# Cross attention of layer 0: its four projections as matmuls on quarters of the array

## The edit

Each projection becomes two matmuls of 64x64 by 512 columns, one for each slice, on a quarter of the array each; the zero blocks are no longer multiplied. Queries and keys are crossed: channels on partitions 0 to 63 come out on 64 to 127 and the other way round. Output and values stay straight. The scores see queries and keys crossed alike; the probabilities come out in crossed rows, and attending reads them at `(r + 2) % 4`. The waits are taken out of the projections and stand ahead of each pair. The output and the queries follow each other, as before, but both wait first. The keys move behind the first quarter of attending and stand directly ahead of the values. The weights in memory, the order of bank use and the other engines' programs are unchanged.

```diff
--- before.py
+++ after.py
@@ -1088,19 +1088,30 @@
             @block.tensor
             def _(pe):
 
+                def halves(out, j, src, crossed):
+
+                    for n in range(2):
+                        rows_at, to = 64 * n, 64 * (1 - n if crossed else n)
+                        part = slice(rows_at, rows_at + 64)
+                        mm = pe.matmul(out[to:to + 64], wts[part, j, part], src[part], start=True, stop=True, tile_position=(rows_at, to))
+                    return mm
+
                 def project_q(turn):
+                    halves(bank("q", turn), 0, xt[:, turn % XR, :], True).then_inc(q_done, 1)
+
+                def project_k(turn):
+                    halves(bank("k", turn), 1, ct[:, turn % CR, :], True).then_inc(k_done, 1)
+
+                def project_v(turn):
+                    halves(bank("v", turn), 2, ct[:, turn % CR, :], False).then_inc(v_done, 1)
+
+                def wait_for_q(turn):
                     pe.wait_ge(xt_in[turn % XR], 16 * ((turn + XR - 1) // XR))
                     wait_for_bank(pe, "q", turn)
-                    pe.matmul(bank("q", turn), wts[:, 0, :], xt[:, turn % XR, :], start=True, stop=True).then_inc(q_done, 1)
-
-                def project_k(turn):
+
+                def wait_for_k(turn):
                     pe.wait_ge(ct_in[turn % CR], 16 * ((turn + CR - 1) // CR))
                     wait_for_bank(pe, "k", turn)
-                    pe.matmul(bank("k", turn), wts[:, 1, :], ct[:, turn % CR, :], start=True, stop=True).then_inc(k_done, 1)
-
-                def project_v(turn):
-                    wait_for_bank(pe, "v", turn)
-                    pe.matmul(bank("v", turn), wts[:, 2, :], ct[:, turn % CR, :], start=True, stop=True).then_inc(v_done, 1)
 
                 def turn_v(turn):
 
@@ -1154,16 +1165,17 @@
                                 i = 2 * phase + b
                                 part, c, u = slice(32 * i, 32 * i + 32), n // 2, n % 2
                                 mm = pe.matmul(ps_o[32 * r:32 * r + 32, b, n, :, :].rearrange("p h a -> p (h a)"),
-                                               vT[part, turn % 2, u, c, 32 * r:32 * r + 32], pT[part, turn % 2, r, c, 64 * u:64 * u + 64],
+                                               vT[part, turn % 2, u, c, 32 * r:32 * r + 32], pT[part, turn % 2, (r + 2) % 4, c, 64 * u:64 * u + 64],
                                                start=True, stop=True, tile_position=(32 * i, 32 * r))
                     if half == 1:
                         mm.then_inc(o_done, 1)
 
-                def output(turn):
+                def wait_for_output(turn):
                     pe.wait_ge(o_step, 6 * turn)
                     wait_for_bank(pe, "y", turn)
-                    pe.matmul(bank("y", turn), wts[:, 3, :], o[:, :, :, :].rearrange("p i (c u) a -> p c i (u a)", u=2), start=True, stop=True
-                              ).then_inc(y_done, 1)
+
+                def output(turn):
+                    halves(bank("y", turn), 3, o[:, :, :, :].rearrange("p i (c u) a -> p c i (u a)", u=2), False).then_inc(y_done, 1)
 
                 pe.wait_ge(consts, N_CONST)
                 pe.wait_ge(tables, 1)
@@ -1171,15 +1183,23 @@
                     if real(t + 1):
                         scores(t + 1, 0)
                     if real(t - 2):
+                        wait_for_output(t - 2)
+                    if real(t + 2):
+                        wait_for_q(t + 2)
+                    if real(t - 2):
                         output(t - 2)
                     if real(t + 2):
                         project_q(t + 2)
                     if real(t + 1):
                         scores(t + 1, 1)
+                    if real(t - 1):
+                        attend(t - 1, 0, 0)
+                    if real(t + 2):
+                        wait_for_k(t + 2)
+                    if real(t):
+                        wait_for_bank(pe, "v", t)
                     if real(t + 2):
                         project_k(t + 2)
-                    if real(t - 1):
-                        attend(t - 1, 0, 0)
                     if real(t):
                         project_v(t)
                     if real(t - 1):
```

## What the kernel has to compute

```python
def _pointwise(W, b, t):
    return jnp.einsum('oc,bct->bot', W, t) + b[None, :, None]
q = _pointwise(Wq, bq, x)
k = _pointwise(Wk, bk, cond)
v = _pointwise(Wv, bv, cond)
k = jnp.pad(k, ((0, 0), (0, 0), (pad_left, pad_right)))
v = jnp.pad(v, ((0, 0), (0, 0), (pad_left, pad_right)))
idx = jnp.arange(T)[:, None] + jnp.arange(W)[None, :]       # W = 16
k_win = k[:, :, idx].reshape(B, H, hd, T, W)
v_win = v[:, :, idx].reshape(B, H, hd, T, W)
qh = q.reshape(B, H, hd, T)
dots = jnp.einsum('bhdt,bhdtw->bhtw', qh, k_win) * scale
attn = jax.nn.softmax(dots, axis=-1)
out = jnp.einsum('bhtw,bhdtw->bhdt', attn, v_win)
return _pointwise(Wo, bo, out.reshape(B, C, T))
```

## Where the time went without the edit

| | |
|---|---|
| median of 3 runs | 1396.74 us |
| the profiled execution's own time | 1399.96 us |
| its span, slowest core (core 1) | 1398.0 us |
| spans of the 8 cores | 1365.6 to 1398.0 us |
| TensorE (PE) busy | 1120.7 us, 80% |
| VectorE (DVE) busy | 1000.8 us, 72% |
| ScalarE (ACT) busy | 683.0 us, 49% |
| GpSimd (POOL) busy | 361.9 us, 26% |
| first to last projection of queries in this stage | 321.3 to 592.1 us |

### Profiler output for the unedited kernel

One profiled execution on the slowest core, in us unless ns is written; L12 is line 12 of the kernel. 1 busy time (PEld: TensorE's weight loads), 2 busy tenths in 40 slices (PEclk: granted clock), 3 DMA queues, 4 the chain that ended last, 5 costly groups with the idle time before them and its releaser, 6 DMA issues. The chain is left out here.

```text
span 1398.0 us, 33981 instructions; the slowest of 8 cores (1365.6 to 1398.0 us)
## 1 busy us (share of the span) xinstructions
PE 1120.7 (80%) x14794; PEld 674.0 (48%) x14794; DVE 1000.8 (72%) x1499; ACT 683.0 (49%) x986; POOL 361.9 (26%) x268
## 2 busy tenths in 40 slices
PE   3798899856989899884899999920489998599967
PEld 1565556533666666563444444400157664233455
DVE  3788888842688888865766489989537998668633
ACT  2466566532656656552222299879234543234311
POOL 0365555540222334332000032234000112101110
PEclk9899999975999999885899999965688887559789
DMA  5111111003012221101210022435464663211000
GB/s 140 45 40 47 47 47 54 19 29 104 22 58 69 64 67 49 34 19 47 61 31 8 4 100 100 143 127 174 93 200 120 161 194 109 80 29 37 1 1 15
DMA packets 54943, 97.42 MB, mean 70 GB/s; under 512 B 14380, under 2 KB 17548, under 8 KB 53420
## 3 DMA queue, kind: packets, MB, share of 16 engines
q1 hardware_dynamic: 54796, 95.26, 22.4%
HBM read 75.06 MB, written 20.19 MB: 68 GB/s over the span
## 5 line engine op out<-in xcount | busy, mean ns | idle before, releaser
L1556 PE MATMUL f0g_ps_w<-f0x_xqT,f0u_wgu 128*128 128x512 f16 (+1 forms) x1056 | 232.1, 380 | 5.3 <-ACT f0g_up L1602 4.0
L1556 PEld LDWEIGHTS f0g_ps_w<-f0x_xqT,f0u_wgu 128*128 128x128 f16 (+1 forms) x1056 | 105.5, 101 | 127.3 <-ACT f0g_up L1602 6.2
L1376 POOL TENSOR_TENSOR c_pr<-c_pr,c_rs 128x1024 f32<-128x1024 f32 x32 | 60.5, 1909 | 186.0 <-DVE c_rs L1310 186.0
L1237 ACT ACTIVATE c_pr<-c_dots 128x1024 f32<-128x1024 f32 x32 | 33.8, 1057 | 117.5 <-DVE c_dots L1300 117.5
L1808 POOL TENSOR_SCALAR f_inner<-f0g_gate_count,f0g_gate_par 128x512 f32<-128x512 uint16 (+1 forms) x44 | 33.7, 767 | 214.1 <-ACT f0g_gate_count L1592 214.1
L1129 PE MATMUL c_ps_s<-c_kp,c_q 32*64 32x32 f32 x4096 | 78.6, 232 | 12.2 <-issue 12.2
L1129 PEld LDWEIGHTS c_ps_s<-c_kp,c_q 32*64 32x64 f32 x4096 | 73.8, 150 | 28.6 <-issue 28.6
L569 PE MATMUL a_ps_qkv<-a_w_all,a_xT 128*128 128x512 f16 (+1 forms) x384 | 68.6, 337 | 13.4 <-DVE a_xT L57 13.4
L1296 DVE TENSOR_REDUCE c_mx<-c_ps_s 128x32 f32<-128x1024 f32 x32 | 39.2, 1225 | 54.8 <-PE c_ps_s L1129 54.8
L1581 ACT ACTIVATE f_inner<-f0g_ps_w 128x512 f32<-128x512 f32 (+1 forms) x44 | 26.2, 597 | 90.0 <-PE f0g_ps_w L1556 90.0
L1156 PEld LDWEIGHTS c_ps_o<-c_pT,c_vT 32*32 32x32 f32 x4096 | 45.2, 107 | 43.5 <-issue 35.0
(11 more groups left out here) (351 smaller groups left out, 2731.1 us busy)
## 6 DMA issues: line engine op xcount, KB each, us to landing
up_scratch<-f0g_up SPq DMA_DIRECT2D x40, 256.0 KB, 2.4
f0x_xqT<-up_scratch SPq DMA_DIRECT2D x10, 1024.0 KB, 5.0
h_stage<-in_latent_q SPq DMA_DIRECT2D x8, 1024.0 KB, 10.7
h_stage<-in_latent_o SPq DMA_DIRECT2D x8, 1024.0 KB, 10.4
c_ct<-in_ctx SPq DMA_DIRECT2D x18, 256.0 KB, 3.8
a_xt<-in_x SPq DMA_DIRECT2D x16, 256.0 KB, 3.6
x_after<-a_xn SPq DMA_DIRECT2D x16, 256.0 KB, 2.5
c_xt<-x_after SPq DMA_DIRECT2D x16, 256.0 KB, 2.9
```

The costliest lines, as they stand in the source:

```text
L1376: nc.gpsimd.tensor_tensor(part, part, per_row(rs, g).unsqueeze(2).broadcast_to([P, 2 * SLOTS, SPAN]), ALU.mult).then_inc(probs_ready, 1)
L1556: mm = pe.matmul(ps_w[0:r, bank, :], wgu[:, a, m, c, it * P:it * P + r], xqT[:, g, b, c, :], start=(c, a, b) == products[0], stop=(c, a, b ...
```

## Forecast, written ahead of the run

At full clock ScalarE's copy of the queries was taken to hold the values, at half clock TensorE. From 1396.7 us, less 1 (full clock), less 9 (half clock), plus 4 (idle time's clock cost): about 1391 us, range 1373 to 1413.

## Timing with the edit

Change in run time: +0.76%.

The kernel became slower: 1410.32 us median (1394.32 to 1431.08, 20 runs) against 1400.08 us for the kernel before in the same comparison (1386.13 to 1482.01, 20 runs). The ratio is 1.0076, with a 95% interval of 1.0042 to 1.011; the median differs by 10.2 us. The profiled execution has a span of 1408.8 us on its slowest core.

What follows compares the result with a forecast made beforehand.

Steps and rivals of the forecast that it cites:

- Four quarters run in the time of one projection: Cross attention of layer 0: four quarter matmuls overlap, saving some 2.1 us of TensorE work per turn, 34 us in all.
- A turn at full clock gains nothing: ScalarE's copy of the queries, not TensorE's queue, holds the values: 0.1 us gained per full-clock turn, 12 turns about 1 us.
- At half clock the removed work counts: In half-clock stretches TensorE is late, so hidden projections save 15 us at most; 9 us taken, as ScalarE's chain eats part.
- The new idle time costs 4 us through the clock: With 2 us more TensorE idle per turn, more of the stage may run at 1.2 GHz; 4 us charged.
- The way to the other side: The strongest case for a slower kernel, about 1412 us; slower by over 0.2% was given a chance of 0.36.
- half clock in every turn: The new idle gap in front of the keys brings TensorE to half clock in every turn: about 1412 us.
- quarters that follow each other: Quarters do not overlap, so keys and values take 1.1 us more behind ScalarE's release in each of 16 turns: about 1412 us.
- the rivals: Explanations set in the experiments against less work lowering the clock: the new order with earlier waits, and the quarters as such.
- Quarters as such: Experiments' rival 2: four quarters at once themselves lower TensorE's clock; with work put back, 0.76 stays and 1415 us or more.
- The order: Experiments' rival 1: the new order and earlier waits cost the time; with work put back, 1407 us or more.

## Afterwards

### Why the prediction was wrong

It forecast 1391 us, faster, and the kernel was slower by a ratio of 1.0076 (1410.32 us). That 1410 lies inside the stated range of 1373 to 1413 is owed to the width of the range; the terms behind it add up to a gain. The main cause: TensorE's granted clock in this stage fell from 0.85 to 0.75, because TensorE had less to do and waited more. A turn spent 9.06 us at 1.2 GHz instead of 3.79, and this cost more than the quarters saved. That less work is enough for it is shown by a run that only left half of the columns of queries and output out of the kernel before, with full-array matmuls, old order and old waits. With 0.85 us less of matmul work per turn the stage's clock fell from 0.85 to 0.79, and the stage took 332.6 us instead of 327.0. The change took out 1.9 us: 0.754 and 335.1 us.

**Four quarters run in the time of one projection: right.** Output and queries, on four quarters, were over in 1.08 us at full clock, where each alone took 1.1 and the two 1.98. The work saved per turn is 1.9 us, a little less than the 2.1 forecast.

**A turn at full clock gains nothing, since ScalarE's copy of the queries holds the values: right as far as the traces reach.** The fitted length of a full-clock turn is 17.04 us before and 17.19 after, the same within its error, though the second figure is extrapolated. The keys now wait for ScalarE too: 2.12 us in the one turn that kept its clock, close to the 2 us forecast, and 10.0 us in 8 waits on core 1 in all, since low clock made TensorE late in the other turns.

**At half clock the removed work counts, worth 9 us: right in kind, too small.** By the fits a microsecond at half clock lengthened a turn by 0.529 us before and by 0.268 after. At the old 3.79 us of it per turn this would save 3.79 x 0.261 = 0.99 us a turn, 16 us in 16 turns. In the one turn where five cores kept the old clock, it took 17.3 to 17.7 us, against 18.3 to 19.3 before.

**The new idle time costs 4 us through the clock: this step failed.** The extra 5.27 us at half clock per turn, at 0.268 each, cost 1.41 us a turn, 22.6 us in all. The sum per turn is +0.15 - 0.99 + 1.41 = +0.57 us, 9 us in 16 turns, and the stage was measured 8.1 us longer. The sum has to come out near that, as the fit goes through the means; how it divides into gain and loss is worked out, not measured. The prediction treated the clock as given, with a small surcharge for a gap. The clock in fact followed the work: it was 0.754 with nothing put back, 0.80 with one full-array matmul put back per turn and 0.845 with two.

**The way to the other side.** The prediction named half clock in every turn, brought by the new gap, as the strongest one, beside quarters that follow each other, and gave 1412 us for them. The first is close to what came: every one of 96 turns had at least 3.4 us at half clock. It was given too small a chance, and its mechanism was only half of it, since the run with half of the columns lost the clock without that gap. The 1412 us themselves are loose: 16 times 1.1 us is 17.6 us, which gives 1414 from 1396.7 and 1409 from 1391.

The Trainium skill, TensorE: Matmul & The Clock Gate, What's actually happening, says that the throttled state is the default and that activity releases it. The runs agree, with a lower clock in every variant that took work out or added a wait, and a higher one where work was put back.

**What the rivals were worth.** Quarters as such cost nothing that is clear of the noise: cut straight, so that the pairs run one behind the other, they took 344.3 us of stage at 0.816, and full-array matmuls in the same order 343.3 us at 0.81. The order does cost. On the full array, with the keys behind the first part of attending and the common waits ahead of each pair, the stage was 16.3 us longer and the kernel slower by a ratio of 1.0104, since keys and values then stand together behind ScalarE's release. On quarters that pair takes 1.09 us at full clock, as the values alone did. The change loses without moving the keys too: with keys and values back in their old places and only output and queries on four quarters, the kernel was still slower by a ratio of 1.0052 and its stage 5.9 us longer, at a clock of 0.806. What moving the keys adds to the loss beyond that is not known, and neither is what the common wait of output and queries costs by itself.

What stays open: putting work back returned the clock, but not clearly the time. With the full 1.9 us put back as two full-array matmuls the ratio was 1.0026 (0.9989 to 1.0062), the stage in the trace was 337.5 us, and the mean span of the cores 7.6 us above that of before. The filler ran on the path where the clock was low (3.77 us for the two). No run held the clock up without adding to the path, so the 13 us that the quarters would bring at the old clock (16 x (0.99 - 0.15)) are worked out from the fit, not measured. How the amount of work and the place of the waits share in the clock isn't settled either: the old work in the new order had 0.81, between the two.

### What to carry to other kernels

Where the granted clock of a stage lies between its two levels, as here, TensorE's time is not a fixed price list: before you take work from it, ask what else holds the turn at full clock. If another engine's chain does, the work removed can turn into waiting, and the clock can fall, as here from 0.85 to 0.75; then everything that TensorE still has on the path gets slower. Take the clock and the time at half clock from both traces, turn by turn, and compare turns of the same clock, before you judge the saving. Shortening the other engine's chain first (here ScalarE's four passes over the queries) should take the idle time away with it; that was not tried.

### What the runs showed of the hardware

- A matmul that nobody needs can be nearly free: one full-array 128x128 by 512 float32 projection more per turn (about 1.1 us at 2.4 GHz) lengthened the mean turn only from 19.61 to 19.71 us, with the clock going from 0.754 to 0.80.
- The clock fell in a stage where TensorE was busy for 280 of 320 us, and one fall came in a wait of 0.79 us. In another turn a wait of 2.12 us passed at full clock, and the fall came behind the 1.09 us of matmuls that followed. Its busy share hardly told the stages apart (285 us at 0.86, 280 us at 0.76, 291 us at 0.77), since low clock stretches the work that is left.
- The clock did not tell half of the array from all of it: 0.816 with projections on two quarters at a time, 0.81 with the full array, for the same time in the same order.
- Less matmul work alone made the kernel longer: with 0.85 us per turn left out, the mean span of the cores went from 1380.6 to 1385.8 us and the stage's clock from 0.85 to 0.79.
- Four 64x64 matmuls by 512 columns in float32, eight instructions, run side by side in 1.08 us at 2.4 GHz, where two full-array projections took 1.98. Among the four are pairs that share rows of the array and pairs that share columns.
